# Weight preparation of a quantised layer, made in the last round and the tail of the stage ahead of it

## The edit

The delta stage's function now only records its arguments, and the quantised layer's function runs both. The preparation block is gone. Its pieces are put into the delta stage's own lists: 12 of the 24 dequantisations, and the high parts of LoRA factors, into the last round (which is taken out of the loop, with its neighbour of the same chunk); the rest into the tail, in a list of its own (`TAIL`). All tiles of both stages are placed by hand, so that weights and their inputs lie over tiles that the delta stage no longer needs at that point. Transposes of a tile go through a ring of two banks of PSUM in place of four. The LoRA product is one fp32r product of 96 rows (high·high, low·high, high·low stacked), accumulated into the bank of the transposed tile, in place of an fp32 product and an addition on VectorE. The layer's first input tiles are loaded in the tail, and its steps walk through the rows by batch and chunk in the way the delta stage does.

```diff
 def delta_rule_layer(nc, x, w, consts, masks, x1):
+    ASKED["delta"] = (x, w, consts, masks, x1)
+def quantised_mlp_layer(nc, x1, w, consts, x3):
+    x, w_delta, consts, masks, x1 = ASKED["delta"]
+    kept = KeptInSbuf(nc, w, x1.shape)
+    delta_rule_and_weights(nc, x, w_delta, consts, masks, x1, w, kept)
+    quantised_mlp_steps(nc, x1, w, x3, kept)
...
+        w_lo, xT_hi, xT_lo, x_res[0] = lay(W_at[4], [
+            ("w_lo", [P, KT, PROJ], F32R), ("xT_hi", [P, GB, KT, P], F32R), ("xT_lo", [P, GB, KT, P], F32R), ("x_res0", [P, GB, dim], F32)], W_at[6])
...
+        rows_of = lay(at_of["w_st"], [("rows0", [P, KT, dim], F32)]) + lay(at_of["x_in0"], [("rows1", [P, KT, dim], F32)])
+        rows_of += lay(at_of["x_in1"], [("rows2", [P, KT, dim], F32)]) + lay(at_of["w_hi"], [("rows3", [P, KT, dim], F32)])
...
+        MORE = {("KS", 0, True): [("unit", 0, False)] + dequants((0, 0), (0, 1), (0, 2)),
+                ("xT", 3, False): dequants((0, 3), (1, 0), (1, 1)),
+                ("ab", 0, False): dequants((1, 2), (1, 3), (2, 0), (2, 1), (2, 2), (2, 3))}
+        for i in range(EARLY):
+            MORE["X", i + 2, False] = [("la_hi", i, False)]
+        for i in range(3):
+            MORE["Y", i + 4, False] = [("lb_hi", i, False)]
+        ORDER_LAST = []
+        for piece in ORDER:
+            ORDER_LAST += [piece] + MORE.get(piece, [])
+        def tail(text):
+            order = []
+            for word in text.split():
+                what, *i = word.split(".")
+                i = tuple(int(v) for v in i)
+                order.append((what, i if len(i) > 1 else i[0] if i else 0, True))
+            return order
+        TAIL = tail("""
+            lb_lo KS lbT.0 lbT.1 la_lo.0 la_lo.1 U tile.0.0 PT dequant.3.0 tile.0.1 low.0.0 S dequant.3.1 low.0.1 tile.0.2 O low.0.2 tile.0.3
+            ogT low.0.3 lbT.2 lbT.3 attn.0 tile.1.0 attn.1 z.0 low.1.0 tile.1.1 attn.2 z.1 norm.0 low.1.1 tile.1.2 attn.3 z.2 norm.1 la_lo.2
+            low.1.2 tile.1.3 z.3 norm.2 la_lo.3 low.1.3 tile.2.0 norm.3 la_hi.4 la_hi.5 dequant.3.2 low.2.0 tile.2.1 dequant.3.3 low.2.1 tile.2.2
+            dequant.4.0 low.2.2 tile.2.3 dequant.4.1 low.2.3 lbT.4 lbT.5 tile.3.0 la_lo.4 dequant.4.2 low.3.0 tile.3.1 la_lo.5 dequant.4.3 low.3.1 tile.3.2
+            dequant.5.0 low.3.2 tile.3.3 dequant.5.1 low.3.3 tile.4.0 dequant.5.2 low.4.0 tile.4.1 dequant.5.3 low.4.1 tile.4.2 low.4.2 tile.4.3 low.4.3
+            tile.5.0 low.5.0 tile.5.1 low.5.1 tile.5.2 low.5.2 tile.5.3 low.5.3 whole_banks""")
+        RING = [piece[:2] for piece in TAIL if piece[0] in ("lbT", "tile")]
...
-            with eng.Fori(1, CHUNKS) as c:
+            with eng.Fori(1, CHUNKS - 1) as c:
...
-            for what, i, recurrence in ORDER:
-                if what in pieces and recurrence:
+            preparation(CHUNKS - 1, 0, (CHUNKS - 2, 1))
+            preparation(CHUNKS - 1, 1, (CHUNKS - 1, 0), ORDER_LAST)
+            for what, i, _ in TAIL:
+                if what in pieces:
...
+            def load_rows(l):
+                sp.dma_start(rows_of[l % 4][:, :, :].bitcast(I32), q["qweights"][l].rearrange("(k p) d -> p k d", p=P)).then_inc(q_in[l], 16)
+            def load_la(st, layers, arrived):
+                for i in range(3):
+                    sp.dma_start(st[i * RANK:(i + 1) * RANK, :, :], q["lora_a"][layers].rearrange("l r d -> r l d")).then_inc(w_[arrived], 16)
+            sp.wait_ge(s_["w_hi_done"], 2)
+            sp.wait_ge(s_["w_lo_done"], 2)
+            sp.wait_ge(s_["w_ab_done"], 2)
+            load_rows(0)
+            sp.wait_ge(s_["xT_ps"], GB * (GROUPS * CHUNKS - 1))
+            load_rows(1)
+            sp.wait_ge(s_["xT_ps"], GB * GROUPS * CHUNKS)
+            load_rows(2)
+            sp.wait_ge(s_["proj_ps"], GB * GROUPS * CHUNKS)
+            load_rows(3)
+            load_la(la_st_early, slice(0, EARLY), "la_early_in")
+            sp.wait_ge(s_["qkT_ps"], GB * GROUPS * CHUNKS)
+            sp.wait_ge(s_["kbv_done"], 3 * GROUPS * CHUNKS)
+            sp.dma_start(lb[:, :, :], q["lora_b"].rearrange("l (k p) r -> p (l k) r", p=P)).then_inc(w_["lb_in"], 16)
+            store(CHUNKS - 1, 0)
+            sp.wait_ge(s_["inverse_ps"], 2 * GROUPS * CHUNKS)
+            for i, l in enumerate(kept.BIAS_LAYERS):
+                sp.dma_start(kept.b_all[:, i, :], q["biases"][l:l + 1, :].to_broadcast([P, dim])).then_inc(w_["b_all_in"], 16)
+            sp.wait_ge(s_["PT_ps"], GROUPS * CHUNKS)
+            load_la(la_st_late, slice(EARLY, QLAYERS), "la_late_in")
+            sp.wait_ge(w_["rows_used"], 1)
+            load_rows(4)
+            sp.wait_ge(s_["S_done"], GB * GROUPS * CHUNKS)
+            sp.wait_ge(s_["x1_out"], 16 * GROUPS)
             for g in range(GROUPS):
-                store(CHUNKS - 1, g)
+                sp.dma_start(kept.x_in[g][:, :, :], rows(x1, 0, g)).then_inc(w_["x_first"], 16)
+            sp.wait_ge(w_["rows_used"], 2)
+            load_rows(5)
+            store(CHUNKS - 1, 1)
...
+            def lb_hi(c, g, i):
+                act.wait_ge(w_["lb_in"], 16)
+                part = slice(2 * KT * i, 2 * KT * (i + 1))
+                nc.scalar.activation(lb3[:, part, 0:2, :], lb[:, part, :].unsqueeze(2).to_broadcast([P, 2 * KT, 2, RANK]), ACT.Copy).then_inc(w_["lb_hi_done"], 1)
+            def la_hi(c, g, l):
+                act.wait_ge(w_["la_early_in" if l < EARLY else "la_late_in"], 48)
+                nc.scalar.activation(of_layer(la_early, la_late, l), of_layer(la_st_early, la_st_late, l), ACT.Copy).then_inc(w_["la_hi_done"], 1)
+            def lbT_(c, g, l):
+                act.wait_ge(w_["lbT_ps"], l + 1)
+                nc.scalar.activation(of_layer(lbT_early, lbT_late, l), ring_bank("lbT", l)[0:STACK, :], ACT.Copy).then_inc(w_["lbT_done"], 1)
+            def tile(c, g, i):
+                l, j = i
+                act.wait_ge(w_["wT_ps"], KT * l + j + 1)
+                nc.scalar.activation(kept.W_hi[l][:, j, :], ring_bank("tile", i)[:, :], ACT.Copy).then_inc(w_["W_hi_done"], 1)
...
+            def dequant(c, g, i):
+                l, k = i
+                dve.wait_ge(q_in[l], 16)
+                tile = rows_of[l % 4][:, k, :].rearrange("p (g n) -> p g n", g=QGROUPS)
+                nc.vector.scalar_tensor_tensor(tile, tile.bitcast(I32), QUANT_STEP, scale[:, l, k, :].unsqueeze(2).to_broadcast([P, QGROUPS, dim // QGROUPS]),
+                                               ALU.subtract, ALU.mult).then_inc(w_["dequant_done"], 1)
+            def lb_lo(c, g, _):
+                dve.wait_ge(w_["lb_hi_done"], 3)
+                nc.vector.tensor_tensor(lb3[:, :, 2, :], lb[:, :, :], as_f32(lb3[:, :, 0, :]), ALU.subtract).then_inc(w_["lb_lo_done"], 1)
+            def la_lo(c, g, l):
+                dve.wait_ge(w_["la_hi_done"], l + 1)
+                la = of_layer(la_early, la_late, l)[A_LO, :]
+                nc.vector.tensor_tensor(la, of_layer(la_st_early, la_st_late, l)[A_LO, :], as_f32(la), ALU.subtract).then_inc(w_["la_lo_done"], 1)
+            def low(c, g, i):
+                l, j = i
+                dve.wait_ge(w_["W_hi_done"], KT * l + j + 1)
+                nc.vector.tensor_tensor(kept.W_lo[l][:, j, :], ring_bank("tile", i)[:, :], as_f32(kept.W_hi[l][:, j, :]), ALU.subtract).then_inc(w_["W_lo_done"], 1)
...
+            def lbT_(c, g, l):
+                if l == 0:
+                    pe.wait_ge(w_["lb_lo_done"], 1)
+                ring_free(pe, "lbT", l)
+                for k in range(KT):
+                    last = nc.tensor.transpose(ring_bank("lbT", l)[0:STACK, k * P:(k + 1) * P], as_f32(lb3[:, KT * l + k, :, :]).rearrange("p c r -> p (c r)"), ident)
+                last.then_inc(w_["lbT_ps"], 1)
+            def tile(c, g, i):
+                l, j = i
+                if j == 0:
+                    pe.wait_ge(w_["dequant_done"], KT * l + KT)
+                ring_free(pe, "tile", i)
+                out = ring_bank("tile", i)
+                for k in range(KT):
+                    last = mm(out[:, k * P:(k + 1) * P], rows_of[l % 4][:, k, j * P:(j + 1) * P], ident, start=k == 0, stop=False, is_transpose=True, skip_group_check=True)
+                if j == KT - 1:
+                    last.then_inc(w_["rows_used"], 1)
+                if j == 0:
+                    pe.wait_ge(w_["la_lo_done"], l + 1)
+                    pe.wait_ge(w_["lbT_done"], l + 1)
+                mm(out[:, :], of_layer(la_early, la_late, l)[:, j * P:(j + 1) * P], of_layer(lbT_early, lbT_late, l), start=False, stop=True,
+                   skip_group_check=True).then_inc(w_["wT_ps"], 1)
+            def whole_banks(c, g, _):
+                pe.wait_ge(s_["S_done"], GB * (GROUPS * c + g + 1))
+                for out in (p_small, p_wide, *p_pair):
+                    mm(out[:, :], la_late[:, 0, 0:P], lbT_late[:, 0, :], start=True, stop=True)
...
-                def dequant(l, k):
-                    dve.wait_ge(q_in[k], 16 * l + 16)
```

(168 more changed lines are left out.)

203 lines of the change are left out of this document (51 added, 152 removed).

## The computation

```python
# delta rule, 8 batches x 1024 steps, dim 512, state 128x128 per batch
S_new = a * (S - b * (Sk[:, :, None] * k_t[:, None, :])) + b * (v_t[:, :, None] * k_t[:, None, :])
o = jnp.einsum('bi,bij->bj', q_t, S_new) * g_t
x = _layernorm(x + (o @ Wo + bo))
# quantised layer: six linear layers 512x512, LoRA rank 32
w = (q.astype(jnp.float32) / 7.5 - 1.0) * jnp.repeat(scale, 16, axis=1)
y = jnp.einsum('btd,od->bto', h, w) + bias + lora_b(lora_a(h))
```

## Baseline

| | before |
|---|---|
| median of three runs | 2662.42 us |
| profiled execution, own time | 2663.34 us |
| its span | 2661.5 us |
| TensorE busy | 2529.0 us (95%) |
| VectorE busy | 1643.5 us (62%) |
| ScalarE busy | 1261.3 us (47%) |
| GpSimd busy | 666.0 us (25%) |
| mean granted clock of TensorE | 0.968 |

### Its profile

The page is one execution under the profiler, slowest core; times in us unless marked ns, Lnnn a source line. Parts: engine busy times, 40 slices in busy tenths (PEclk is TensorE's granted clock), DMA queues, the critical chain, the costliest instruction groups (busy, mean ns, idle before and its releaser), DMA issues. The chain is left out here.

```text
span 2661.5 us, 38939 instructions
## 1 busy us (share of the span) xinstructions
PE 2529.0 (95%) x13100; PEld 2052.4 (77%) x13100; DVE 1643.5 (62%) x2853; ACT 1261.3 (47%) x2414; POOL 666.0 (25%) x1027
## 2 busy tenths in 40 slices
PE   6999999999995999999999999999999959999998
PEld 5878878788783488888888888888888848888886
DVE  2556465565563666767666675766666646667666
ACT  3444444444441344343344444443434437777775
POOL 2123122222230011112121111112121114555555
PEclk7999999999996699999999999999999979999999
DMA  3111212112115101102020100202020042322331
GB/s 118 48 64 50 77 63 78 48 63 80 46 39 130 52 1 54 42 16 79 0 95 0 63 32 16 79 16 79 0 95 0 36 151 74 130 96 95 102 119 64
DMA packets 100761, 165.55 MB, mean 62 GB/s; under 512 B 18596, under 2 KB 21924, under 8 KB 100580
## 3 DMA queue, kind: packets, MB, share of 16 engines
q1 hardware_dynamic: 87632, 161.56, 17.7%
q10 hardware_dynamic: 13076, 3.32, 0.7%
HBM read 114.53 MB, written 50.33 MB: 62 GB/s over the span
## 5 line engine op out<-in xcount | busy, mean ns | idle before, releaser
L1079 ACT ACTIVATE quant_g_hi<-quant_bank,quant_beta,quant_gamma 128x512 fp32r<-128x512 f32 x192 | 150.7, 785 | 395.2 <-PE quant_bank L1221 395.2
L1052 POOL TENSOR_SCALAR quant_var<-quant_mv 128x1 f32<-128x1 f32 x256 | 57.2, 223 | 1001.6 <-DVE quant_mv L1123 1001.6
L1204 PE MATMUL quant_bank<-quant_W_hi,quant_h_hi 128*128 128x512 f32 x768 | 305.4, 398 | 0.3 <-DVE quant_h_lo L1112 0.3
L1205 PE MATMUL quant_bank<-quant_W_lo,quant_h_hi 128*128 128x512 f32 x768 | 303.5, 395 | 0.0
L1206 PE MATMUL quant_bank<-quant_W_hi,quant_h_lo 128*128 128x512 f32 x768 | 303.4, 395 | 0.0
L1121 DVE BATCH_NORM_STATS2 quant_stats<-quant_bank 128x6 f32<-128x512 f32 x192 | 133.9, 697 | 196.4 <-PE quant_bank L1206 196.4
L1547 DVE TENSOR_TENSOR mlp_g_lo<-mlp_p_h,mlp_g_hi 128x512 fp32r<-128x512 f32 x256 | 176.4, 689 | 113.8 <-ACT mlp_p_h L1487 113.8
L1486 ACT ACTIVATE mlp_g_hi<-mlp_p_h,mlp_b 128x512 fp32r<-128x512 f32 x256 | 177.5, 693 | 69.5 <-PE mlp_p_h L1587 62.0
L1231 PE MATMUL quant_bank<-quant_g_hi,quant_W_hi 128*128 128x512 f32 x512 | 205.2, 401 | 0.0
L1232 PE MATMUL quant_bank<-quant_g_hi,quant_W_lo 128*128 128x512 f32 x512 | 202.5, 396 | 0.0
L1233 PE MATMUL quant_bank<-quant_g_lo,quant_W_hi 128*128 128x512 f32 x512 | 202.4, 395 | 0.0
(11 more groups left out here) (223 smaller groups left out, 6216.5 us busy)
## 6 DMA issues: line engine op xcount, KB each, us to landing
delta_x_in<-L_attn_x_d SPq DMA_DIRECT2D x16, 1024.0 KB, 6.2
delta_x_res<-L_attn_x_d SPq DMA_DIRECT2D x16, 1024.0 KB, 7.5
x_d<-delta_z SPq DMA_DIRECT2D x16, 1024.0 KB, 5.2
quant_x_in<-x_d SPq DMA_DIRECT2D x16, 1024.0 KB, 5.7
quant_y<-x_d SPq DMA_DIRECT2D x16, 1024.0 KB, 5.6
x_d<-quant_y SPq DMA_DIRECT2D x16, 1024.0 KB, 4.8
mlp_x_in<-x_d SPq DMA_DIRECT2D x16, 1024.0 KB, 9.8
mlp_x_res<-x_d SPq DMA_DIRECT2D x16, 1024.0 KB, 8.1
```

The lines of the kernel that those rows point to most:

```text
L1079: nc.scalar.activation(g_hi[m][:, k, :], tr[k][:, :], ACT.Gelu, bias=beta[:, b, k:k + 1], scale=gamma[:, b, k:k + 1])
L1204: mm(out, x_hi, W_hi[:, 2 * b, k, :], start=False, stop=False, skip_group_check=True)
L1205: mm(out, x_hi, W_lo[:, 2 * b, k, :], start=False, stop=False, skip_group_check=True)
```

## Expected

The stretch from delta tail to last weight was taken to lie wholly on the path, with VectorE's 43 us and the two banks bounding its new 55 us; 2662.4 - 64 + 6 = 2604, predicted 2605 us, 2590 to 2623.

## On the chip

New time over old: 0.9743, so faster.

The changed kernel takes 2592.11 us (2591.21 to 2592.91, 4 runs) against 2660.47 us (2658.31 to 2662.65, 4 runs) of the kernel before: a ratio of 0.9743, 95% interval 0.9726 to 0.9760, 68.4 us less. The profiled execution took 2591.87 us, its span is 2589.9 us, 71.6 us shorter.

What follows compares the result with a forecast made beforehand.

Steps and rivals of the forecast that it cites:

- Tail and weights: Delta tail, load wait and weight making before the quantised layer: 55 us in place of 119.4 us, 64 us less.
- VectorE's share: VectorE after the last round: tail 12.8 us, splits 16.6, 12 dequantisations 8.2, LoRA parts some 5; 43 us.
- waits of the ring: Two PSUM banks in the weight preparation: 30 pieces at about 2.7 to 3.3 us each take 40 to 50 us.
- the tail's own chain: Dependences within the delta tail: they add idle time, given no size of its own within the 55 us.
- The last round: Last delta round: 12 dequantisations, 8.2 us on VectorE behind late loads, partly hidden; 6 us paid back.
- This slack: Between bR and wU: VectorE idle 3.3 us, TensorE asks for wU 3.7 us after it is ready, hiding a part.
- The part ahead of the last round: Delta stage before its last round: no term in the sum, so taken as unchanged.
- What lies behind the preparation: Quantised layer after the last weight: no term in the sum, so taken as unchanged.
- The way to slower: Last round and tail: loads some 30 us late, ring pieces twice their estimate at half clock; 2675 us; slower 0.01.

## Afterwards

### Why the prediction was right, and where its terms were off

The prediction was 2605 us, 2590 to 2623 us. The measured 2592.11 us lie inside that range, but 13 us under the 2605 and only 2 us above the lower end. The forecast was that the tail with the weights shrinks by 64 us, that the last round pays back 6 us, and that the rest stays. All the larger misses went the same way, and 2 of the 13 us are the kernel before, which measured 2660.47 us in place of 2662.42.

The main cause of the gain is that making the weights got shorter and no longer waits for its loads; laying it beside other work is the smaller part. With every piece of weight work put behind the delta stage, so that nothing of it runs beside the tail or in the last round, the kernel took 2604.64 us, still 57.9 us under the kernel before. Three parts, each counted from bR (the VectorE subtraction that opens a round's recurrence) of the tail to the end of the last low part of a weight (118.9 us before, 51.4 us after):

| what | how measured | us |
|---|---|---|
| another preparation: the LoRA product in fp32r, no addition on VectorE, another order of pieces and loads | the changed kernel without overlap and with late loads against the kernel before: 85.0 against 118.9 us | 33.9 |
| loads not waited for | early loads against late ones, both without overlap: 63.9 against 85.0 us | 21.2 |
| work beside the tail and in the last round | the changed kernel against the one with all weight pieces behind the tail: 51.4 against 63.9 us | 12.5 |

The parts were taken off one after another, so each holds for what was left at that point. Half of the gain is the first. It splits again: 25.7 us in the loop over the tiles (63.71 against 38.05 us) and 8.2 us ahead of its first low part (55.2 against 47.0 us). The loop before was bound by TensorE at granted clock 0.50 (the lower of its two levels, 1.2 GHz): 2.07 us of plain fp32 product and 1.11 us of transposes for a period of 3.04 us. The kernel before with nothing but that product made in fp32r, from the high parts alone, 0.79 us a tile at the same clock, took 2637.77 us, 24.7 us less than before. By the traces this is 23.7 of the 33.9 us; the rest was not taken apart.

That price is one of the product in that loop at that clock, not of the product alone. The changed kernel with its stacked product put back into plain fp32 took 2600.26 us, only 8.1 us more: the clock there was 1.00 and 0.89, the fp32 product took 1.02 us in most tiles, and 5.4 us of the difference lie in the tail. What holds the old loop at 0.50 was not found (last section).

Point by point:

- Tail and weights, counted from the last masked copy of the last round, were forecast at 55 us in place of 119.4, so 64 us less: measured 53.2 us (794.4 to 847.6) in place of 120.7 us (797.6 to 918.3), 67.5 us less. VectorE's share was put at 43 us and is 41.2 us (40.1 us from the last bR on and 1.1 us ahead of it). What remains for waits of the ring (the two PSUM banks that the tiles share) and the tail's own chain is 12 us in the forecast and 12.0 us in the trace. The way of adding up was right, and the term 3.5 us too small: 1.3 us because the old weights ended at 918.3 and not at 917, 1.8 us in VectorE's share and the rest in rounding.
- The last round was forecast to lose 6 us: it lost 0.3 us (47.27 against 46.93 us). This is the step that failed. VectorE did wait 4.81 us for the first late load and did spend 8.2 us on 12 dequantisations. But in the kernel before, the VectorE product wU lay ready for 3.7 us before TensorE came to it in the order of its list, and TensorE was busy for 44.58 of the round's 46.93 us. This slack was seen and only partly counted. It took up nearly the whole wait: wU was now ready 0.06 us ahead of its use, which came 0.14 us later than before, counted from bR. Without any weight piece in that round it took 46.91 us, so all of them together cost 0.36 us.
- The part ahead of the last round was forecast unchanged: 3.5 us less. It goes with the clock in the first round, described in the last section: granted 0.64 and 0.68 over 40 to 60 us before, 0.83 and 1.00 after. These 3.5 us are luck, since the prediction had no reason for them.
- What lies behind the preparation was forecast unchanged: the step into the layer is 1.1 us longer, the rest 2.0 us shorter. About 1 us of that is a shorter wait of the low-rank stage for its first input (15.9 against 16.9 us in all); the rest is not explained.
- The way to slower, loads some 30 us late and ring pieces at twice their price by half clock, did not come: the only wait for a weight load was 4.81 us. Half clock did come in part: 8 of the 24 tiles had their product at 0.78 us, the lower level, and the others at 0.47 to 0.49 us; the mean clock of the tail's stretches was 0.96, 0.78 and 0.78. Its sum, 130 in place of 119 us on 2662.4, comes to 2673 us and not to 2675.

The prediction did not say how the 64 us divide. That the loop itself was worth about as much as the loads could be read from the kernel before: over 62.00 us TensorE was busy for 61.93 us at clock 0.50 and VectorE for only 40.48 us. So some 21.5 us of that loop stood only for TensorE (an estimate from these two numbers), against a wait of 20.4 us for the first load.

The Trainium skill, "TensorE: Matmul & The Clock Gate", section "Why this matters for your kernels", says that a matmul 32 rows deep takes the same time as one of 128 rows. The traces agree for 32 and 96 rows: the fp32r product of 512 columns took 0.79 us with 32 rows (the kernel before with only that edit) and 0.78 us with 96 rows (the changed kernel), both at clock 0.50. So stacking three products of 32 rows cost TensorE nothing over one.

### What to carry to other kernels

When a change moves a piece of work beside another, first price the piece where it stands: which engine bounds its loop, at which granted clock, and whether the loop waits for loads. Here a cheaper preparation and loads started early gave 55 of the 67.5 us that the stretch got shorter, with no weight piece beside the tail. Work put on VectorE in a round that TensorE bounds cost 0.36 us here, because what TensorE takes from VectorE had lain ready for 3.7 us. That slack is read from the timeline, as the distance from the producer's end to the consumer's start, and is to be counted in full. Products of few rows that are added up (high and low parts) can be stacked into one deeper product: here three of 32 rows took TensorE the time of one, while the low parts of the stack cost VectorE 5.3 us in all.

### What the runs showed of the hardware that was not expected

A busy TensorE is not enough for the upper clock level. In the weight loop of the kernel before it was busy for 61.93 of 62.00 us and stayed at 0.50, with fp32 products of 32 rows; in that kernel with fp32r products of 32 rows it was busy for 38.13 of 41.00 us, at 0.50 too. The changed kernel with its weight pieces behind the tail had clock 1.00 with TensorE busy for only 22.89 of 32.74 us, in fp32r products of 96 rows and the same kind of transposes. And with the stacked product of 96 rows in plain fp32 the tail had 1.00 and 0.89, where the fp32r product had 0.78. So the type of the product does not decide. The rows of the product fit these runs, but the loops also differ in the order and spacing of their pieces, and a product of 32 rows in the changed kernel was not run: which property decides is open.

The Trainium skill, same page, section "Part 4: PE-mode transpose", says that transposes do not count as work of TensorE in the way that products do, for the clock. Here that can't be the whole reason: in the loop that stayed at 0.50 the product took 2.07 of 3.04 us of each tile, and in the one that ran at 1.00 only 11.2 of 32.74 us in all (23 recorded products at a mean of 0.486 us).

The first round ran at different clocks in kernels whose engines do the same work up to there. The kernel before and the changed one, 40 to 60 us:

```profile
40.00:50.00 10.00, 5.98 (x24) 4.41 (x24) 4.87 (x8) 1.97 (x4) 4.63 (x5) 0.64 0.01 2
50.00:60.00 10.00, 9.29 (x55) 9.06 (x56) 3.17 (x7) 3.60 (x10) 3.09 (x3) 0.68 0.00 0
```

```profile
40.00:50.00 10.00, 5.24 (x27) 3.93 (x28) 5.56 (x8) 1.96 (x4) 4.39 (x5) 0.83 0.01 2
50.00:60.00 10.00, 10.00 (x80) 9.24 (x79) 3.58 (x8) 5.76 (x15) 3.36 (x3) 1.00 0.00 0
```

Ahead of this, from 39.9 to 42.4 us, TensorE pauses for VectorE in both, and in both it comes back at the lower level (0.55 and 0.51 from 42.4 to 45.6 us). Then they part; first the kernel before, then the changed one:

```profile
45.60:56.00 10.40, 8.49 (x37) 7.79 (x38) 2.31 (x4) 1.70 (x5) 7.25 (x5) 0.50 0.00 0
```

```profile
45.60:56.00 10.40, 8.22 (x63) 7.41 (x64) 3.61 (x7) 3.75 (x10) 7.26 (x5) 0.99 0.00 0
```

The kernel before does 37 instructions there and the changed one 63. The first bR comes at 71.49 against 68.05 us: the 3.5 us that every later event of the delta stage inherits. The other kernels have the bR ahead of the last round at 748.48 us (all pieces behind the tail), 748.43 (that and late loads), 750.20 (fp32 product) and 751.30 us (kernel before with the fp32r product), against 748.97 us in the changed kernel and 752.49 us in the kernel before.

The kernel with the fp32 product differs from the changed one only in the tail, and still had 0.50 and 0.86 in these two stretches and was 1.2 us later:

```profile
40.00:50.00 10.00, 7.14 (x28) 5.57 (x29) 3.65 (x5) 1.96 (x4) 5.80 (x4) 0.50 0.00 0
50.00:60.00 10.00, 10.00 (x71) 9.38 (x69) 3.15 (x8) 4.98 (x13) 1.45 (x2) 0.86 0.00 0
```

In the same way the kernel before with the fp32r product was 1.2 us earlier than the kernel before, with the same program up to there. So 1.2 us of such a difference come without any change of the work. Whether all of the 3.5 us do is not shown: the changed kernel also issues four more loads at the start and places its tiles elsewhere, and each kernel was traced once. What sets the clock there was not tested, and a few us of such a difference should not be credited to a change.
